# A graph network kernel: nodes on 128 lanes, group words in the first loop's block, merge beside row gathers

## The diff under test

Nodes lie on 128 lanes, 49 each, and are searched in 5 chunks of 10 with three buffers. The constants that the sample search needs are made first; the wide conversions of `iota_i` and of the edge indices stand behind the search. The group words, with the load of `gt` and the store of `meta1`, move into the first loop's block, ahead of VectorE's first message. `xt`, `w0` and `wu` are used on 16 partitions and no longer cleared. The merge and the last block become one: row gathers start right behind the two head gathers, five buffers deep, and the rows that the merge changes get an output of their own, scattered over `out` at the end. VectorE's products there are halved, the reduction is a tree of additions, and ScalarE's logarithms and exponentials of the seven steps stand around those of the merge.

```diff
-TN = N // P
-RN = 17
+PL = 128
+TN = -(-N // PL)
+RN = 10
+NEAR = 3
 GP = 128
 G4 = 4
+NTB = 5
...
-SAMPLE_STEP = 2
+SAMPLE_STEP = 3
 SEARCHES = (TN + 1) // RN
+assert SEARCHES * RN == TN + 1 and PL * TN >= N
...
+            near = tsb("near", [PL, NEAR, RN, SBL], I32)
...
-                sp.wait_ge(meta_step, 9)
-                sp.dma_start(meta0, m0[:, :, :]).then_inc(meta_out, 16)
                 for b in range(NB):
                     sp.wait_ge(b_copied, 2 * (b + 1))
                     sp.dma_start(btab[b * 128 * LO:(b + 1) * 128 * LO, :].rearrange("(p l) c -> p (l c)", l=LO),
                                  bst[:, b % 2, :, :].rearrange("p l c -> p (l c)")).then_inc(btab_out[b % 2], 16)
+                sp.wait_ge(meta_step, 9)
+                sp.dma_start(meta0, m0[:, :, :]).then_inc(meta_out, 16)
                 for h in range(2):
...
-                sp.wait_ge(gtab_out, 16 * TN)
-                sp.dma_start(gt[:, :, :].rearrange("p t c -> p (t c)"),
-                             gtab.rearrange("(p t) c -> p (t c)", p=GP)).then_inc(gtab_in, 16)
...
-                sp.wait_ge(g_step, GROUP_STEPS)
-                sp.dma_start(meta1, m1[:, :, :]).then_inc(meta_out, 16)
-                sp.wait_ge(meta_out, 32)
+                sp.wait_ge(meta_out, 16)
...
+                g.iota(iota_n[:, 0:TN + 1], [[1, TN + 1]], base=0, channel_multiplier=TN).then_inc(consts_made, 1)
+                g.memset(ident[:, :], 0.0).then_inc(zero_made, 1)
+                g.wait_ge(zero_made, 1)
+                g.affine_select(out=ident[:, :], in_=ident[:, :], compare_op=ALU.not_equal, fill=1.0, base=0,
+                                pattern=[[-1, 128]], channel_multiplier=1).then_inc(consts_made, 1)
...
-                g.memset(w0[:, :], 0.0).then_inc(consts_made, 1)
-                g.memset(wu[:, :], 0.0).then_inc(consts_made, 1)
-                g.memset(xt[:, :, :], 0.0).then_inc(consts_made, 1)
...
-                    g.wait_ge(g_step, KNOWN_STEP[c] if c < 2 else BLOCK_STEP + (c - 1) * RN)
+                    g.wait_ge(g_step, KNOWN_STEP[c] if c < NEAR else BLOCK_STEP + (c - NEAR + 1) * RN)
...
-                v.wait_ge(consts_made, 7)
-                v.tensor_copy(iota_hi[:, :], iota_i[:, 0:HI]).then_inc(meta_step, 1)
-                v.tensor_copy(iota_lo[:, :], iota_i[:, 0:LO]).then_inc(meta_step, 1)
-                v.tensor_copy(iota_p[:, 0:1], iota_i[:, HI:HI + 1]).then_inc(meta_step, 1)
-                v.wait_ge(index_in, 64)
-
-                v.tensor_copy(blk0[:, 0], bj(dsti)).then_inc(meta_step, 1)
-                v.tensor_scalar(blk0[:, 1], bj(srci), 3, None, ALU.logical_shift_right).then_inc(meta_step, 1)
-                v.tensor_scalar(blk0[:, 2], bj(srci), LO - 1, None, ALU.bitwise_and).then_inc(meta_step, 1)
-                v.wait_ge(meta_step, 7)
-                for b, n in ((0, J), (1, TWICE - J)):
-                    again = blk0[Q:LANES, 1, b, 0:n]
-                    v.tensor_scalar(again, again, OUTSIDE, None, ALU.bitwise_or).then_inc(meta_step, 1)
...
+                v.wait_ge(consts_made, 2)
+                link(v, v.tensor_copy(node[:, :], iota_n[0:PL, 0:TN + 1]))
                 v.wait_ge(sample_in, 16)
                 v.tensor_copy(smp[:, :], smpi[:, :])
-                v.memset(fone[:, :], 1.0)
-                v.tensor_copy(grp[:, :], iota_n[:, TN + 1:])
-                link(v.tensor_copy(node[:, :], iota_n[0:P, 0:TN + 1]))
-
-                link(v.tensor_tensor(smpd[:, :, :], ident[0:P, 0:P].unsqueeze(2).to_broadcast([P, P, SMP]),
+                link(v, v.memset(fone[:, :], 1.0))
+                link(v, v.tensor_tensor(smpd[:, :, :], ident[0:P, 0:P].unsqueeze(2).to_broadcast([P, P, SMP]),
                                      smp[:, :].unsqueeze(1).to_broadcast([P, P, SMP]), ALU.mult))
                 assert count[0] == SAMPLE_STEP
+                v.tensor_copy(identb[:, :], ident[:, :])
+                v.wait_ge(consts_made, 4)
+                v.tensor_copy(grp[:, :], iota_n[:, TN + 1:])
                 v.wait_ge(g_pe, 1)
-                link(v.tensor_copy(srow[:, :], pg[0:P, 0, 0:P * SMP]))
+                link(v, v.tensor_copy(srow[:, :], pg[0:PL, 0, 0:P * SMP]))
...
+                v.wait_ge(consts_made, 6)
+                v.tensor_copy(iota_hi[:, :], iota_i[:, 0:HI]).then_inc(meta_step, 1)
+                v.tensor_copy(iota_lo[:, :], iota_i[:, 0:LO]).then_inc(meta_step, 1)
+                v.tensor_copy(iota_p[:, 0:1], iota_i[:, HI:HI + 1]).then_inc(meta_step, 1)
+                v.wait_ge(index_in, 64)
+
+                v.tensor_copy(blk0[:, 0], bj(dsti)).then_inc(meta_step, 1)
+                v.tensor_scalar(blk0[:, 1], bj(srci), 3, None, ALU.logical_shift_right).then_inc(meta_step, 1)
+                v.tensor_scalar(blk0[:, 2], bj(srci), LO - 1, None, ALU.bitwise_and).then_inc(meta_step, 1)
+                v.wait_ge(meta_step, 7)
+                for b, n in ((0, J), (1, TWICE - J)):
+                    again = blk0[Q:LANES, 1, b, 0:n]
+                    v.tensor_scalar(again, again, OUTSIDE, None, ALU.bitwise_or).then_inc(meta_step, 1)
...
+                sp.wait_ge(gtab_out, 16 * TN)
+                sp.dma_start(gt[:, :, :].rearrange("p t c -> p (t c)"),
+                             gtab.rearrange("(p t) c -> p (t c)", p=GP)).then_inc(gtab_in, 16)
...
+                sp.wait_ge(g_step, GROUP_STEPS)
+                sp.dma_start(meta1, m1[:, :, :]).then_inc(meta_out, 16)
...
+                def group_words():
+                    v.wait_ge(gtab_in, 16)
+                    for f in range(4):
+                        note(v.tensor_tensor_scan(fill[:, f, :], gt[:, :, f], gt[:, :, f], -1.0, ALU.max, ALU.max))
+                    v.wait_ge(g_step, count[0])
+                    link(v, v.tensor_copy(prep[:, :], fill[:, :, GT - 1]))
...
+                group_words()
                 messages(0, 0, 0)
...
-                        ins = pe.matmul(pc[:, s % 2, r * C:(r + 1) * C], xt[:, 2 * s + r, :], wu[:, :], start=True, stop=True)
+                        ins = pe.matmul(pc[:, s % 2, r * C:(r + 1) * C], xt[:, 2 * s + r, :], wu[0:D, :], start=True, stop=True)
...
+            tab = tsb("tab", [128, NTB, LO * D, 2, D])
+            ft = tsb("ft", [128, NB, LO, D])
+            inv = tsb("inv", [128, 2, LO * D, D])
+            least = tsb("least", [128, 1])
...
+                sp.wait_ge(n_step, 10)
+                nfull = FULL * 128 * LO
...
+            @block.gpsimd
+            def _(g):
+                at = bass.IndirectOffsetOnAxis(ap=hrow[:, 0:1], axis=0)
+                g.indirect_dma_start(ht[:, 0, 0:C], None, smax, at).then_inc(head_in, 16)
+                g.indirect_dma_start(ht[:, 0, C:3 * C], None, ssum, at).then_inc(head_in, 16)
+                for b in range(NB):
+                    if b >= NTB:
+                        g.wait_ge(f_step, FS * (b - NTB + 1))
+                    for l in range(LO):
+                        g.indirect_dma_start(tab[:, b % NTB, l * D:(l + 1) * D, :, :].rearrange("p i a o -> p (i a o)"), None,
+                                             ssum,
+                                             bass.IndirectOffsetOnAxis(ap=lasti[:, b, l:l + 1], axis=0)).then_inc(row_in[b], 16)
+                    if b == 0:
+                        g.wait_ge(nodes_made, 2)
+                        for s in range(2):
+                            g.indirect_dma_start(xm[:, s, :], None, x1tab,
+                                                 bass.IndirectOffsetOnAxis(ap=nodex[:, s:s + 1], axis=0)).then_inc(xm_in, 16)
+                g.wait_ge(m_step, 12)
+                g.wait_ge(out_out, 48)
+                for s in range(2):
+                    g.indirect_dma_start(out, bass.IndirectOffsetOnAxis(ap=nodeo[:, s:s + 1], axis=0), ym[:, s, :], None,
+                                         bounds_check=N - 1, oob_is_err=False).then_inc(m_out, 16)
+                g.wait_ge(m_out, 32)
...
+                def merged_features():
+                    v.wait_ge(m_guessed, 1)
+                    s, t = msum[:, :, :, 0, :], msum[:, :, :, 1, :]
+                    v.tensor_tensor(t, t, minv[:, :, :, :], ALU.mult).then_inc(m_step, 1)
+                    v.tensor_tensor(s, s, minv[:, :, :, :], ALU.mult).then_inc(m_step, 1)
+                    v.wait_ge(m_step, 2)
+                    for h in range(2):
+                        ins = v.scalar_tensor_tensor(out=t[:, h], in0=s[:, h], scalar=-2.0, in1=t[:, h], op0=ALU.add, op1=ALU.mult)
+                    ins.then_inc(m_step, 1)
+                    v.wait_ge(m_step, 3)
...
+                def merged_end():
+                    v.wait_ge(m_root, 1)
+                    v.reciprocal(mstat[:, 0, :], mstat[:, 2, :]).then_inc(n_step, 1)
+                    v.wait_ge(n_step, 1)
+                    v.tensor_tensor(ym[:, :, :], ymc[:, :, :], mstat[:, 0, :].unsqueeze(2).to_broadcast([GP, 2, D]), ALU.mult).then_inc(m_step, 1)
+
+                def features(b):
```

(225 more changed lines are left out.)

346 lines of the change are left out of this document (159 added, 187 removed).

## What the kernel has to compute

```python
# layer 0
m = einsum('ei,ej,ijh->eh', x[dst], edge_attr_8, W_msg_tp) / sqrt(128)
m = silu(m) @ W_msg_lin / 4
agg = segment_sum(m, src, 6250)
u = silu(einsum('ni,nh,ihk->nk', x, agg, W_upd_tp) / 16) @ W_upd_lin / 4
x = layernorm(x + x + u)
# layer 1
w_m = (edge_attr_16 @ W_msg + b_msg).reshape(E, 16, 16)
w_a = (edge_attr_16 @ W_attn + b_attn).reshape(E, 16, 16)
e1, e2 = w_m * x[src][:, :, None], w_a * x[src][:, :, None]
attn = softmax of e2 over the edges of one dst, for each of the 256 channels
x = layernorm(x + segment_sum(e1 * attn, dst, 6250).sum(axis=1))
```

## The kernel as it stood

| what | us |
|---|---|
| time, median of 3 runs | 5745.73 (5745.12 to 5749.31) |
| profiled execution, its time / its span | 5744.73 / 5742.9 |
| VectorE busy | 4921.3 (86%) |
| GpSimd busy | 4204.2 (73%) |
| TensorE busy | 4032.0 (70%) |
| ScalarE busy | 2497.8 (43%) |
| VectorE's conversion of `iota_hi` (L316) | 3.69 to 13.18 |
| group words on VectorE (L428 to L481) | 217.66 to 237.75 |
| first loop's block begins on VectorE | 243.10 |
| second loop's last store is issued | 5583.83 |
| last row gather's data are there, ScalarE goes on | 5715.82 |

### Profiler output for the unedited kernel

How to read it: one execution, slowest core, us unless ns; L and a number is a source line. 1 busy time by engine, 2 the same in 40 slices (tenths; PEclk the granted TensorE clock), 3 DMA queues, 4 the chain that set the end, 5 groups by cost and what they waited for, 6 DMA issues and landing times. The chain is left out here.

```text
span 5742.9 us, 67980 instructions
## 1 busy us (share of the span) xinstructions
PE 4032.0 (70%) x16467; PEld 1919.2 (33%) x16615; DVE 4921.3 (86%) x8216; ACT 2497.8 (43%) x4550; POOL 4204.2 (73%) x3896
## 2 busy tenths in 40 slices
PE   1078787777777878857777777777777777777760
PEld 1044444444444444423333332333223333333220
DVE  5277777777877777779999999999999999999986
ACT  1022222222222222226666666666666666666643
POOL 6577777777777777547777777777777777777735
PEclk6599999999999999979999999999999999999995
DMA  4133333333333333212222222222222222222213
GB/s 140 38 77 77 77 77 77 77 77 77 78 76 78 77 77 76 61 29 77 78 76 76 75 76 75 75 74 75 75 75 75 75 77 76 74 74 74 75 66 107
DMA packets 362615, 434.55 MB, mean 76 GB/s; under 512 B 180947, under 2 KB 268270, under 8 KB 362327
## 3 DMA queue, kind: packets, MB, share of 16 engines
q0 software_dynamic: 140032, 187.51, 14.4%
q1 hardware_dynamic: 222551, 246.69, 13.4%
HBM read 214.05 MB, written 219.80 MB: 76 GB/s over the span
## 5 line engine op out<-in xcount | busy, mean ns | idle before, releaser
L1060 POOL DMA_INDIRECT xg<-x1tab,edge x1712 | 1874.9, 1095 | 578.8 <-issue 516.1
L680 POOL DMA_INDIRECT bg<-btab,mt x1568 | 1680.8, 1072 | 479.2 <-issue 476.7
L1138 PE MATMUL ps<-work,ident 128*128 128x512 f32 x3424 | 1725.1, 627 | 324.4 <-DVE work L1233 236.1
L813 PE MATMUL pagg<-ohh,stt 128*128 128x512 bf16 x4557 | 1655.0, 401 | 341.8 <-DVE ohh L733 341.7
L814 PE MATMUL pagg<-ohh,stt 128*128 128x270 bf16 x4704 | 1374.8, 292 | 127.5 <-DVE ohh L733 118.5
L1190 DVE TENSOR_TENSOR work<-pw,xg 128x1024 f32<-128x1024 f32 x856 | 992.4, 1210 | 71.7 <-PE pw L1132 43.4
L1138 PEld LDWEIGHTS ps<-work,ident 128*128 128x128 f32 x3424 | 645.0, 198 | 947.8 <-issue 773.6
L1132 PE MATMUL pw<-w,et 99*128 99x512 bf16 x1712 | 560.9, 420 | 513.4 <-DVE work L1190 512.0
L1109 ACT ACTIVATE work<-work,mt 128x256 f32<-128x256 f32 x1712 | 775.7, 500 | 224.2 <-DVE work L1190 207.6
L813 PEld LDWEIGHTS pagg<-ohh,stt 128*128 128x128 bf16 x4704 | 483.0, 103 | 1132.6 <-DVE ohh L733 523.8
L776 ACT CAST joined<-rest 128x256 bf16<-128x256 f32 x196 | 79.7, 407 | 1571.5 <-DVE rest L703 1571.5
(11 more groups left out here) (244 smaller groups left out, 3443.7 us busy)
## 6 DMA issues: line engine op xcount, KB each, us to landing
ssum<-state SPq DMA_DIRECT2D x214, 512.0 KB, 2.7
smax<-state SPq DMA_DIRECT2D x214, 256.0 KB, 2.8
etab<-joined SPq DMA_DIRECT2D x389, 102.0 KB, 2.4
xg<-x1tab,edge POOLq DMA_INDIRECT x1712
bg<-btab,mt POOLq DMA_INDIRECT x1568
e<-in_edge_attr_dram SPq DMA_DIRECT2D x392, 32.0 KB, 2.1
edge<-etab,mt POOLq DMA_INDIRECT x428
e<-in_edge_attr_dram SPq DMA_DIRECT2D x392, 16.0 KB
```

Of the source, the lines that this page charges most:

```text
L680: g.indirect_dma_start(bg[:, h, i, :], None, btab, bass.IndirectOffsetOnAxis(ap=mt[:, h, 0, i:i + 1], axis=0)).then_inc(gathered[h], 16)
L813: pe.matmul(pagg[:, 0, :], w, ohh[:, h, i, 0:CUT], start=False, stop=False, skip_group_check=True)
L1060: g.indirect_dma_start(xg[:, b % 4, i, :], None, x1tab, bass.IndirectOffsetOnAxis(ap=edge[:, b, i, EW - 1:EW], axis=0)).then_inc(x_in[b % ...
L1138: return pe.matmul(ps[:, i // G4, :], ident[:, :], work[:, b % 4, i, :, :, :].rearrange("p i a o -> p (i a o)"), start=False, stop=i % G4 ...
```

## A guess before measuring

The prediction took GpSimd's queue of indirect transfers to bound both ends of the program; about 51 us gained in front and 25 at the end gave 5669 us, range 5654 to 5692.

## Measured

The kernel now needs 1.5% less time.

The changed kernel takes 5657.62 us (median of 4 runs, 5650.47 to 5661.15) against 5745.42 us: a ratio of 0.9845, interval [0.9828, 0.9862], or 88 us less. The profiled execution took 5661.15 us, with a span of 5659.4 us against 5742.9 us, so its trace accounts for 83.5 us.

A forecast was written before the change was run, and what follows sets the result against it.

The forecast's parts named there:

- the bound of the first loop: First loop: GpSimd's 1568 gathers leave only 2.5 us idle beyond issue, so an earlier first gather moves everything behind it.
- front gain of 51 us: Before the first message gather: search 12, first chunk 5, counting 4, fewer transfers 3, group words and table 27 us.
- transfers on 128 lanes: Sample search and scatters in front: one near gather and one scatter fewer save 1.6 and 1.5 us.
- Earlier search, smaller chunks: In front: search begins near 9 instead of 21.11 us; first near gather released 5 us sooner; final counting 7, not 11.
- Group words out of GpSimd's path: Before the first message gather: 20 us of group words and some 7 us for the table's return leave GpSimd's path.
- VectorE's late first message: Start of the first loop: VectorE starts some 20 us after its rows; four tiles of gathers, about 11 us each, cover that.
- The end: Merge and last block: gain of 25 us, from earlier row gathers less two `xm` gathers (2.6 us), final scatter and ScalarE's order.
- the same pace: Last block: 56 row gathers begin near 5590.5 instead of 5622.91, 32.4 us sooner, and run as fast as before.
- the final scatter: End of the program: a scatter behind the output costs about 5 us.
- the fifth step: Last block: in ScalarE's new order this step's logarithm waits for the merged norm, a cost set against the gain.

## Review

### Why the prediction was right, and where a step was off

The forecast was 5669 us (5654 to 5692), the measured time 5657.6 us. The direction, the bound of the first loop and both places of the gain were right. Its front gain of 51 us was too small: the trace shows 74.5 us. One term accounts for it. The measured time lies nearer to the forecast than that, because 16.1 us of the lead were lost again between the front and the end in the profiled executions, for which the forecast had no term.

**Main cause of the outcome.** At both ends of the kernel before, GpSimd's indirect transfers set the time, and the change lets them start earlier and, in front, makes each of them cheaper. The largest single part of the 88 us is nodes on 128 instead of 125 lanes, worth 26.2 us between two kernels that differ in this; the group words' new place is worth about 20 us and the new end about 24, each with the old one put back alone; smaller chunks give about 5 and the earlier search 10.9 in the trace. GpSimd issues indirect transfers without a break through the whole of the first loop (2.5 us of idle time beyond issue in 2165 us), so the kernel gets shorter by the lead of the first message gather: 246.8 us before, 172.3 us after. At the end, row gathers that begin beside the merge shorten the stretch from the merge's start to the end from 155.7 to 130.6 us. 74.5 + 25.1 = 99.6, less 16.1 us lost between them, is the 83.5 us of the two traces. In front, the 74.5 us are 10.9 (search starts earlier), 4.7 (first chunk released sooner), 16.3 (near gathers), 5.8 (counts behind them), 13.6 (scatters) and 23.2 (from the last scatter to the first message gather).

**The step that was mis-sized: transfers on 128 lanes.** The forecast counted the new layout as one near gather (a stretch of `dst` for each lane) and one scatter fewer, 3 us. It took the 1340 and 1194 ns that they cost on 125 lanes over to the changed kernel, though message gathers on 128 lanes stood in the same trace with 1072 ns. In fact a near gather fell to 1042 and a scatter to 985 ns, and the two stretches shrank by 16.3 and 13.6 us. Two kernels that differ only in 125 or 128 lanes (and the shape of a small padding tile), with 101 such transfers each, part by 26.2 us in time (5682.5 against 5656.3) and 24.1 us at the first message gather. That is shown; by which mechanism a transfer on 125 lanes costs GpSimd more is not. The Trainium skill, page "DMA: Bandwidth & Descriptors", section "Why a DMA increments its semaphore by 16 and not by 1", says that a transfer runs on the largest number of DMA engines up to 16 that divides the leading dimensions of both its sides; worked out by that rule, as an estimate, 125 lanes would use 5 engines and 128 would use 16. How many engines took part no run here shows; what the traces show is that the packets of the scatters take 8.1% of the engines' time on 125 lanes and 2.6% on 128, and that 51 near gathers are 8160 packets on 125 lanes and 3264 on 128.

**Earlier search, smaller chunks.** The search was forecast to start 12 us earlier, the first chunk to be released 5 us sooner and the counts behind the last gather to take 4 us less; measured were 10.9, 4.7 and 5.8. With chunks of 17 and two buffers put back, on 128 lanes, the first message gather came 11.3 us later, one transfer of each kind more included. No run puts the later search back, so its 10.9 us are read from the two traces alone.

**Group words out of GpSimd's path.** Forecast 27 us for moving them, with the table's load, behind GpSimd's first message gather; that gather moves by 23.5 us when they are put back. Part of the rest is the joint: after scatters on 128 lanes GpSimd is idle for 8.4 us before the next block, after those on 125 lanes for 2.0. That VectorE's late first message would not stall GpSimd was right: it came 34.5 us after the first gather, and the four tiles in hand, about 44 us, covered it. What the forecast left out is that the gathers are slower beside this work, 1143 against 1063 ns over the first 90 us, four gathers or about 5.5 us; whether by VectorE's work or by the 2.2 MB of table and words moved in that stretch is not shown. At the loop's last gather 14.4 of the 23.5 us are left in the two traces, and whether the remaining 3.6 us lost are more than scatter is open. In time the move is worth about 20 us (5671.4 us with the words put back, against an estimated 5651 for the changed kernel on that chip).

**The end.** Forecast 25 us, measured 25.1 us. With the old merge and last block the stretch takes 156.1 us again and the kernel some 24 us more (5674.9 us against an estimated 5651). That the sum came out to a tenth is luck, for its terms were off both ways. Row gathers begin 32.5 us sooner, as forecast, but not at the same pace: one takes 1132 ns instead of 1311, and with both the last row's data are there 39.3 us sooner, counted from the merge's first gather. Behind these data the program then takes 41.3 us where it took 27.1. Of the 14.2 us more, 9.5 are the final scatter, which was forecast at 5: from the issue of the last output store to the end it is 11.8 us instead of 2.4. The other 4.7 us are VectorE's, which is behind when the last rows come.

It is behind because the fifth step did wait as forecast: ScalarE takes its logarithm only behind the square root of the merged rows. Timeline of the kernel after:

```profile
5602.16 0.20 ACT L1556 ACTIVATE mstat<-mstat 128x2 f32<-128x2 f32 x1 [13.28 <-DVE mstat L1485]
...
5603.67 2.00 ACT L1539 ACTIVATE inv<-tab,least 128x2048 f32<-128x2048 f32 x1
...
5609.00 4.63 DVE L1500 TENSOR_TENSOR tab<-tab,inv 128x1024 f32<-128x1024 f32 x4 [6.88 <-ACT inv L1541]
```

VectorE, done with the step before at 5597.5 us and with the merged rows at 5602, starts on the fifth at 5609.0, after 6.9 us of waiting. From there it works through the last three steps without a wait above 0.1 us, so the row gathers no longer set the end.

**What did not count.** The second loop was 10 us longer in the profiled execution of the changed kernel, most of the 16.1 us lost. In six executions, one of each of the six kernels, that unchanged loop took between 3033.6 and 3045.9 us, so this is scatter, and it hid some of the gain: the median of four runs shows 88 us, the trace of the slowest of them 83.5.

### What to carry to other kernels

When one engine's queue of transfers is full from the start of a loop to its end, count only what moves the first transfer of that queue, even if the consumer starts no earlier. Before pricing a row of transfers, look at the same operation elsewhere in the trace with another number of lanes: a transfer on 125 lanes costs GpSimd 0.2 to 0.3 us more than one on 128 here, though it carries three rows fewer. Work laid beside a busy queue is not free; look at the queue's mean duration in that stretch. And where a sum comes out right, compare its terms as well: at the end here, cheaper gathers made up for a dearer last scatter.

### What the runs showed of the hardware

A conversion on VectorE can be held up by a fill on GpSimd. Timeline, first of the kernel before, then of the one after, each with GpSimd's fills beside it:

```profile
3.69 9.49 DVE L316 CAST iota_hi<-iota_i 128x782 f16<-128x782 int32 x1 [3.69 <-POOL ident L287]
...
5.22 6.07 POOL L295 MEMSET xt<- 128x7168 f32 x1
11.24 1.53 POOL L296 MEMSET gt<- 128x1712 f32 x1
...
16.41 0.16 DVE L342 CAST smp<-smpi 125x4 f32<-125x4 int32 x1
```

```profile
3.88 2.71 DVE L331 CAST smp<-smpi 125x4 f32<-125x4 int32 x1 [1.96 <-DMA smpi<-in_dst_dram]
...
5.04 1.52 POOL L309 MEMSET gt<- 128x1712 f32 x1
...
45.94 0.75 DVE L357 CAST iota_hi<-iota_i 128x782 f16<-128x782 int32 x1
```

The same wide conversion takes 9.49 us beside GpSimd's fills and 0.75 us without. The one of four elements takes 0.16 us without and 2.71 us beside them, and ends as the last fill ends (6.59 against 6.56 us). The Trainium skill, page "SBUF — State Buffer", section "Who interferes with whom", says that a VectorE instruction in a two-port mode, which a conversion can enter, and a GpSimd instruction shut each other out, and that the later one waits for the whole of the other. These rows agree that the conversion waits, and here it waits for several fills in a row; in which mode it ran no row shows.

TensorE's granted clock in the node update differs between the two kernels. Busy time by stretch, first the kernel before, where `wu` has 128 rows with zeros, then after, where it has 16; of each the 20 us ahead and 20 us of the product. The columns are the stretch, its length, PE, PEld, DVE, ACT, POOL, granted clock, DMA share, GB/s:

```profile
2420.00:2440.00 20.00, 17.85 (x103) 11.26 (x101) 6.68 (x12) 0.00 (x0) 0.00 (x0) 1.00 0.00 0
2440.00:2460.00 20.00, 13.62 (x49) 8.13 (x48) 19.59 (x25) 0.00 (x0) 0.00 (x0) 1.00 0.00 0
```

```profile
2350.00:2370.00 20.00, 18.52 (x103) 11.58 (x102) 6.67 (x12) 0.00 (x0) 0.00 (x0) 0.95 0.01 2
2370.00:2390.00 20.00, 20.00 (x48) 15.35 (x48) 19.59 (x25) 0.00 (x0) 0.00 (x0) 0.50 0.00 0
```

In the product that is 2.4 GHz before against 1.2 GHz after, with as many matmuls, and TensorE is busier, not idler, at the lower level; ahead of it TensorE was about as busy in both kernels. The rows of the product are what changed in this stretch, but no run isolates them, so their part in it is not shown. VectorE is busy 19.59 of the 20 us in both kernels and bounds the stretch; from the last message gather to the first maxima the changed kernel takes 1.1 us longer.
